# Head weights loaded in three pieces instead of two; in the gated feed-forward, the output scaling moved from VectorE to ScalarE and GpSimd, and the rounding factors made as a pair

## The chip, the cores and the metric

The kernel runs on one core of a Trainium2 chip. The metric is the device time of one execution, in microseconds; lower is better. Before the change three runs gave 1333.19, 1327.70 and 1329.84 us, median 1329.84.

## What is computed

The reference works on x (2048 tokens of width 512, in 4 sequences) and on a context of width 128. Four blocks are added to x in turn, each on a layer norm of x: a masked attention; a gated feed-forward quantized to FP8; a latent attention of 16 heads; routed experts. The change touches the second block and the preparation of the third, which shares a stage with it. Shortened:

```python
def _qlinear(qx, scale_x, scale, W, idx, out_idx=None):
    w_scale = jnp.max(jnp.abs(W[:, idx]), axis=1, keepdims=True) / FP8_MAX
    qw = _fp8(W[:, idx] / w_scale)
    return qx * scale_x @ (qw * w_scale).T * scale
...
qx, sx, sc = _reorder_quantize_x(xf, up_reorder_index)      # per-token maximum / 448, rounded to FP8
g = _qlinear(qx, sx, sc, w_gate, ...)
u = _qlinear(qx, sx, sc, w_up, ...)
t = jax.nn.silu(g) * u                                       # 1408 wide
qt, st, sct = _reorder_quantize_x(t, down_reorder_index)
y = _qlinear(qt, st, sct, w_down, down_reorder_index)
```

Each row of the down product is scaled by one factor of its token and each column by one factor of its weight row. Rounding to FP8 multiplies by 1/step, and adds and subtracts a large number; a second factor, 2^20 / step, gives the magnitudes from which that number is made. For the third block the weights of each head are folded beforehand into two matrices, "a" (512 x 64, from cqT, wqr and wq) and "b" (128 x 512, from wkv and woT), which are stored to HBM.

## The kernel before, in words

The kernel is a row of stages, each one block of instruction streams for the five engines, with semaphores between the engines and a meeting of all engines at each end. Two stages are touched.

**The quantize stage** (from about 64.5 us to 206.9 us) handles 50 items in order: 22 blocks of gate and up weights, 16 tiles of tokens, 12 pieces of the down weights. An item passes ScalarE (L529 and L530: magnitudes and scaled values), VectorE (L681 and L686: two two-input operations that round), TensorE (L618: transposes) and ScalarE again (L541: copy out of PSUM). ScalarE scales item o+1 and then copies out item o-2. There are four slots for items. At a few items VectorE first runs long maxima over many blocks (L634, L645, L639). Woven in, about one head for every 2.7 items, are the 16 heads' foldings, placed by `head_at`: at item o TensorE makes `mid` (L584, from cqT and wqr), one item later b (L590, from wkv and woT), three items after the first a (L597, from wq and mid). ScalarE and VectorE split a and b into two parts (L551, L665; L556, L669, for a only at every second head), and SyncE stores them.

SyncE carries all loads and stores in one written order. A head's weights lie in a buffer for mid and a (cqT, wqr, wq: 544 KB) and one for b (wkv, woT: 320 KB), two slots each. For head k SyncE waits for b's product of k and loads b's weights of k+2 (L473), waits for a's product of k and loads the 544 KB of k+2 (L470), waits for b's rest on VectorE and stores b (L486), and at odd k waits for a's rest (L669) and stores a (L489). TensorE waits for the 544 KB in `head_mid`.

**The gated stage** (206.9 to 372.5 us) handles 16 tiles of 128 tokens, with steps 0 to 20 on each engine. In step n VectorE rounds tile n-3 (L868, L872: both inputs in SBUF), scales gate and up of tile n out of PSUM (L877, L880: one input in PSUM), scales the output of tile n-4 out of PSUM by the token's factor and the columns' factors (L886), and takes the maximum of tile n-1 (L891) and three one-column operations on it: the step (L893), its reciprocal (L895), the product with ROUNDER (L897). Steps 4 to 15, 12 in all, hold everything. GpSimd multiplies gate by up of tile n-1 (L785, released by VectorE's L872 of that step) and adds y of tile n-4 to x (L789). ScalarE applies the two factors (L800, L801) and SiLU (L815), and copies transposes out of PSUM (L809). VectorE's L891 needs L785's product. TensorE's down product is L856; its result sits in the one bank `ps_y`.

## Time and profile before

| | |
|---|---|
| runs | 1333.19, 1327.70, 1329.84 us; median 1329.84 |
| the profiled execution | 1329.3 us, span 1327.5 us |
| quantize stage | 64.5 to 206.9 us |
| gated stage | 206.9 to 372.5 us |
| from the prepare stage to the end | 372.5 to 1327.5 us |
| whole span: PE, DVE, ACT, POOL busy | 85%, 73%, 53%, 32% |
| mean granted clock of TensorE | 0.916 of 2.4 GHz |

PE is TensorE's matmuls (PEld its weight loads), DVE VectorE, ACT ScalarE, POOL GpSimd, SP SyncE. The shares are means over stages with different limits, so they don't say what a stage waits for; for that the stretches are read one by one. L with a number is a line of the kernel. "[3.88 <-DMA x]" behind an instruction is idle time of its engine just before it, and what ended it.

### The profile page before, as it was taken

To read this page: it belongs to the slowest core of one execution; us is meant where nothing else is said; L and a number is where in the kernel's file an instruction comes from. 1 tells how busy PE (TensorE), PEld (TensorE's weight loads), DVE (VectorE), ACT (ScalarE), POOL (GpSimd) and SP (SyncE) were. 2 spreads that over 40 slices of the span, in tenths; PEclk is the share of its full clock that TensorE was granted. 3 is DMA by queue.
4 is the path that set the end of the run, shared out by engine and by line. 5 is a ranking of instruction groups with operands and counts; after the bars stand their busy time and mean duration, and the time that the engine had idled before them with its cause. 6 is when DMAs were issued, how large, how long until landed. Compare 5 with 4: busy or idle time off the path is not lost. (4 is left out here: it accounts for less than half of the span.)

```text
span 1327.5 us, 18857 instructions
## 1 busy us (share of the span) xinstructions
PE 1126.8 (85%) x5605; PEld 845.5 (64%) x5605; DVE 964.4 (73%) x1911; ACT 704.2 (53%) x1402; POOL 420.2 (32%) x390
## 2 busy tenths in 40 slices
PE   5556677988733589999999999999999999959998
PEld 1134553444222467888888888888888887737887
DVE  5888757999874267777777777777777777538886
ACT  4786675666522256656565655555556555412211
POOL 3541002454460143434333333333434333200000
PEclk9966768999775689999999999999999999979999
DMA  8555672000059955243442353332534331051001
GB/s 288 155 177 187 202 249 90 1 32 33 32 158 301 314 196 167 67 131 108 113 125 80 77 156 96 121 99 71 162 87 115 103 84 33 1 207 50 32 32 48
DMA packets 78971, 158.58 MB, mean 119 GB/s; under 512 B 9133, under 2 KB 37575, under 8 KB 78663
## 3 DMA queue, kind: packets, MB, share of 16 engines
q1 hardware_dynamic: 77159, 152.17, 37.6%
q0 software_dynamic: 1760, 5.77, 1.5%
q8 instruction: 26, 0.43, 0.1%
q14 instruction: 26, 0.21, 0.0%
HBM read 85.55 MB, written 38.81 MB: 94 GB/s over the span
## 5 line engine op out<-in xcount | busy, mean ns | idle before, releaser
L1316 POOL TENSOR_TENSOR l_prob<-l_prob,l_rinv 128x512 f32<-128x512 f32 x256 | 266.3, 1040 | 482.5 <-DVE l_rinv L1481 482.5
L1440 ACT ACTIVATE l_pT<-l_psp 128x512 fp32r<-128x512 f32 x256 | 153.3, 599 | 241.5 <-PE l_psp L1358 241.4
L1371 PE MATMUL l_psc<-l_pT,l_kv 128*128 128x512 f32 x768 | 242.4, 424 | 0.0
L1489 DVE TENSOR_REDUCE l_nmax<-l_pss 128x1 f32<-128x512 f32 x256 | 174.8, 683 | 64.2 <-PE l_pss L1351 59.9
L1493 DVE TENSOR_TENSOR l_pT<-l_psp,l_pT 128x512 fp32r<-128x512 f32 x256 | 176.5, 689 | 59.3 <-ACT l_pT L1440 58.7
L1388 PE MATMUL l_pso<-l_outw,l_cT 128*128 (+1 forms) x768 | 207.6, 394 | 3.1 <-DVE l_acc L1506 3.1
L1445 ACT ACTIVATE l_prob<-l_pss,l_nmax 128x512 f32<-128x512 f32 x256 | 175.3, 685 | 46.7 <-DVE l_nmax L1489 41.0
L1388 PEld LDWEIGHTS l_pso<-l_outw,l_cT 128*128 128x128 f32 x768 | 143.8, 188 | 38.1 <-DVE l_acc L1506 4.8
L1358 PE MATMUL l_psp<-ident,l_prob 128*128 128x128 f32 x1024 | 157.4, 276 | 10.4 <-POOL l_prob L1316 10.2
L1351 PE MATMUL l_pss<-l_kst,l_qst 128*128 128x512 f32 x512 | 161.6, 397 | 2.4 <-DMA l_kst<-l_kpair 1.2
L1358 PEld LDWEIGHTS l_psp<-ident,l_prob 128*128 128x128 f32 x1024 | 125.3, 141 | 56.0 <-POOL l_prob L1316 27.8
L1371 PEld LDWEIGHTS l_psc<-l_pT,l_kv 128*128 128x128 f32 x768 | 126.3, 191 | 11.4 <-DVE l_pT L1493 0.2
L1351 PEld LDWEIGHTS l_pss<-l_kst,l_qst 128*128 128x128 f32 x512 | 97.1, 190 | 25.8 <-ACT l_prob L1445 2.2
L1335 PE MATMUL l_psqk<-l_xT,l_aw 128*128 128x512 f32 x384 | 101.9, 402 | 1.4 <-DVE l_kpair L1470 1.4
L785 POOL TENSOR_TENSOR g_gate<-g_gate,g_up 128x1408 f32<-128x1408 f32 x16 | 50.9, 3183 | 144.2 <-DVE g_up L880 83.0
L1335 PEld LDWEIGHTS l_psqk<-l_xT,l_aw 128*128 128x128 f32 x384 | 73.9, 193 | 19.3 <-DVE l_kpair L1470 2.1
L1499 DVE TENSOR_TENSOR l_cT<-l_psc,l_cT 128x512 fp32r<-128x512 f32 x64 | 44.2, 691 | 31.7 <-ACT l_cT L1452 31.7
L1466 DVE TENSOR_TENSOR l_qst<-l_psqk,l_qst 64x512 fp32r<-64x512 f32 x64 | 44.0, 688 | 20.9 <-ACT l_qst L1418 19.9
L827 PE MATMUL g_psg<-w_guT,tokens_qT 128*128 128x512 bf16 (+1 forms) x192 | 42.2, 371 | 14.5 <-DVE g_gate L877 13.6
L1506 DVE TENSOR_TENSOR l_acc<-l_pso,l_acc 128x512 f32<-128x512 f32 x64 | 43.6, 681 | 14.3 <-PE l_pso L1388 14.3
L681 DVE SCALAR_TENSOR_TENSOR w_v<-w_big,w_v 128x512 f32<-128x512 bf16 (+1 forms) x50 | 34.1, 683 | 25.1 <-ACT w_v L530 25.0
L1707 PE MATMUL e_psh<-e_uw,e_xT 128*128 128x512 f32 x192 | 51.9, 423 | 0.0
(196 smaller groups left out, 1766.3 us busy)
## 6 DMA issues: line engine op xcount, KB each, us to landing
l_kst<-l_kpair SPq DMA_DIRECT2D x128, 256.0 KB, 4.4
l_aw<-s_a SPq DMA_DIRECT2D x32, 512.0 KB, 3.3
w_midweights<-in_head_weights SPq DMA_DIRECT2D x16, 544.0 KB, 4.3
s_b<-w_bparts SPq DMA_DIRECT2D x16, 512.0 KB, 5.3
s_xT<-p_xT SPq DMA_DIRECT2D x16, 512.0 KB, 5.9
l_xT<-s_xT SPq DMA_DIRECT2D x16, 512.0 KB, 7.2
l_outw<-s_b SPq DMA_DIRECT2D x16, 512.0 KB, 7.3
w_outweights<-in_head_weights SPq DMA_DIRECT2D x16, 320.0 KB, 4.3
```

Of the source, the lines that this page charges most:

```text
L785: pool.tensor_tensor(gate[:, m % 3, :], gate[:, m % 3, :], up[:, m % 2, :], ALU.mult).then_inc(prod_done, 1)
L1316: pool.tensor_tensor(prob[:, j % 4, :], prob[:, j % 4, :], rinv[:, j % 4:j % 4 + 1].broadcast_to([P, S]), ALU.mult).then_inc(normed, 1)
L1335: ins = pe.matmul(ps_qk[:], a_w[:, slot, x, c, :], xT[:, c, y, :], start=(c == 0 and m == 0), stop=(c == KC - 1 and m == 2))
L1351: ins = pe.matmul(ps_s[:, j % 2, :], q_st[:, pair % 2, h, t * P:(t + 1) * P], k_st[:, pair % 2, h, x, :], start=(x == 0), stop=(x == 1))
L1358: ins = pe.transpose(ps_p[:, at % 2, c * P:(c + 1) * P], prob[:, at % 4, c * P:(c + 1) * P], ident[:])
L1371: ins = pe.matmul(ps_c[:, slot, :], kv[:, x, c, :], pT[:, slot, y, c, :], start=(c == 0 and m == 0), stop=(c == TPB - 1 and m == 2))
L1388: ins = pe.matmul(ps_o[:], cT[:, slot, x, t * P:(t + 1) * P], w, start=((k, x, y) == products[0]), stop=((k, x, y) == products[-1]))
L1440: act.activation(pT[:, (at // 4) % 2, 0, :, (at % 4) * P:(at % 4 + 1) * P], ps_p[:, at % 2, :].rearrange("p (c n) -> p c n", n=P), ACT.Cop ...
L1445: act.activation(prob[:, j % 4, :], ps_s[:, j % 2, :], ACT.Exp, bias=nmax[:, j % 4:j % 4 + 1], accum_out=rsum[:, j % 4:j % 4 + 1]).then_in ...
L1489: dve.tensor_reduce(nmax[:, j % 4:j % 4 + 1], ps_s[:, j % 2, :], AX_X, ALU.max, negate=True).then_inc(max_done, 1)
L1493: dve.tensor_tensor(pT[:, slot, 1, :, cols], ps_p[:, at % 2, :].rearrange("p (c n) -> p c n", n=P), pT[:, slot, 0, :, cols].bitcast(F32), ...
L1707: ins = pe.matmul(ps_h[:, s, :], xT[:, s, c, a, :], u_w[:, c, b, :], start=(c == 0 and m == 0), stop=(c == KC - 1 and m == 2))
```

## The change

Head weights: the 544 KB load is split. `load_mid` brings cqT and wqr only (288 KB), as soon as mid's product of head k is done; `load_queries` brings wq (256 KB) with a semaphore of its own, after a's product, and TensorE waits for it ahead of a. SyncE's order for head k is now mid's load, b's load, queries' load, store of b, store of a.

Gated stage: VectorE's L886 is gone. ScalarE copies the output out of PSUM with the token's factor, first thing after its three operations on tile n-2; GpSimd multiplies it by the columns' factors, waits for itself, and adds. The steps 1/448 and 1/448/2^20 lie in a two-column tile made once by GpSimd; VectorE multiplies both by the maximum in one two-column operation and takes one two-column reciprocal.

Besides, five semaphores that outlive a stage are now cleared at the end of the program.

```diff
+            def head_columns(k, a, b):
+                return d["head_weights"][k // 2][:, (k % 2) * HEAD_WIDTH + a:(k % 2) * HEAD_WIDTH + b]
+
             def load_mid(k):
-                sp.dma_start(mid_weights[:, k % 2, :], d["head_weights"][k // 2][:, (k % 2) * HEAD_WIDTH:(k % 2) * HEAD_WIDTH + MID_WIDTH]).then_inc(mid_loaded[k % 2], 16)
+                sp.dma_start(mid_weights[:, k % 2, :QC * (P + R)], head_columns(k, 0, QC * (P + R))).then_inc(mid_loaded[k % 2], 16)
+
+            def load_queries(k):
+                sp.dma_start(mid_weights[:, k % 2, QC * (P + R):], head_columns(k, QC * (P + R), MID_WIDTH)).then_inc(wq_loaded[k % 2], 16)
...
             for k in range(2):
                 load_mid(k)
                 load_out(k)
+                load_queries(k)
             clear_stale(sp)
             for k in range(H):
                 if k + 2 < H:
+                    sp.wait_ge(mid_mm, k + 1)
+                    load_mid(k + 2)
                     sp.wait_ge(b_mm, k + 1)
                     load_out(k + 2)
                     sp.wait_ge(a_mm, k + 1)
-                    load_mid(k + 2)
+                    load_queries(k + 2)
...
             def head_queries(k):
+                pe.wait_ge(wq_loaded[k % 2], 16 * (k // 2 + 1))
                 pe.wait_ge(mid_done, k + 1)
...
         @block.gpsimd
         def _(pool):
+            pool.memset(htop_steps[:, 0:1], 1.0 / FP8_MAX).then_inc(steps_made, 1)
+            pool.memset(htop_steps[:, 1:2], 1.0 / FP8_MAX / ROUNDER).then_inc(steps_made, 1)
...
                     pool.wait_ge(y_out, m + 1)
+                    pool.tensor_tensor(y[:, m % 2, :], y[:, m % 2, :], scale_rows[:, 2 * FF:2 * FF + D], ALU.mult).then_inc(y_weighed, 1)
+                    pool.wait_ge(y_weighed, m + 1)
                     pool.tensor_tensor(x_res[:, m, :], x_res[:, m, :], y[:, m % 2, :], ALU.add).then_inc(x_done, 1)
...
@@ scalar, between the operations on tile n-2 and the first copy of transposes of tile n-3
+                if runs(n - 4):
+                    m = n - 4
+                    act.wait_ge(down_mm, m + 1)
+                    act.wait_ge(y_scaled, m + 1)
+                    after(act, x_done, m - 1)
+                    act.activation(y[:, m % 2, :], ps_y[:], ACT.Copy, scale=y_scale[:, m:m + 1]).then_inc(y_out, 1)
...
@@ vector
-                    dve.scalar_tensor_tensor(y[:, m % 2, :], ps_y[:], y_scale[:, m:m + 1], scale_rows[:, 2 * FF:2 * FF + D], ALU.mult, ALU.mult).then_inc(y_out, 1)
...
                     dve.tensor_reduce(htop[:, m % 3, 0:1], gate[:, m % 3, :], AX_X, ALU.max, apply_absolute_value=True).then_inc(htops, 1)
-                    dve.wait_ge(htops, 4 * m + 1)
-                    dve.tensor_scalar(htop[:, m % 3, 1:2], htop[:, m % 3, 0:1], 1.0 / FP8_MAX, None, ALU.mult).then_inc(htops, 1)
-                    dve.wait_ge(htops, 4 * m + 2)
-                    dve.reciprocal(htop[:, m % 3, 2:3], htop[:, m % 3, 1:2]).then_inc(htops, 1)
-                    dve.wait_ge(htops, 4 * m + 3)
-                    dve.tensor_scalar(htop[:, m % 3, 3:4], htop[:, m % 3, 2:3], ROUNDER, None, ALU.mult).then_inc(htops, 1)
+                    dve.wait_ge(htops, 3 * m + 1)
+                    dve.tensor_scalar(htop[:, m % 3, 1:3], htop_steps[:], htop[:, m % 3, 0:1], None, ALU.mult).then_inc(htops, 1)
+                    dve.wait_ge(htops, 3 * m + 2)
+                    dve.reciprocal(htop[:, m % 3, 3:5], htop[:, m % 3, 1:3]).then_inc(htops, 1)
+            dve.wait_ge(steps_made, 2)
             steps(step)
```

## Rows read from the trace of the kernel before

**Rows 1.** Windows by stretch: us, busy us and count per engine, clock, DMA share.

```profile
93.90:125.40 31.50, 18.50 (x101) 14.56 (x100) 31.19 (x37) 22.33 (x43) 5.14 (x5) 0.72 0.61 199
125.40:206.90 81.50, 53.58 (x275) 40.13 (x274) 51.87 (x79) 59.20 (x114) 2.93 (x1) 0.67 0.67 225
206.90:372.50 165.60, 136.80 (x736) 64.93 (x736) 145.15 (x144) 96.50 (x97) 72.48 (x32) 0.95 0.09 29
```

**Rows 2.** Waits, 125.4 to 206.9: us in total, times, longest.

```profile
PE w_psm L584 <- DMA w_midweights<-in_head_weights: 21.0, 8, 4.2
ACT w_mid L546 <- PE w_psm L584: 7.7, 5, 2.4
```

**Rows 3.** Waits of SyncE's queue, 125.4 to 206.9.

```profile
SPq L470 <- PE w_psa L597: 39.2, 8, 7.2
```

**Rows 4.** Timeline from 139: start us, us, engine, line, instruction, idle before.

```profile
139.19 1.54 PE L584 MATMUL w_psm<-w_midweights 128*128 128x64 f32 x6 [3.88 <-DMA w_midweights<-in_head_weights]
...
142.23 0.63 PE L618 MATMUL w_pst<-ident_b,w_q 128*128 128x128 bf16 x4
...
142.66 2.02 PE L590 MATMUL w_psb<-w_outweights 128*128 128x512 f32 x2
...
152.18 0.33 SPq L486 DMA_DIRECT2D s_b<-w_bparts  x1
152.25 0.60 ACT L541 ACTIVATE tokens_qT<-w_pst 128x512 bf16<-128x512 bf16 x1 [3.41 <-PE w_pst L618]
...
157.70 0.33 SPq L470 DMA_DIRECT2D w_midweights<-in_head_weights  x1
...
162.18 1.42 PE L584 MATMUL w_psm<-w_midweights 128*128 128x64 f32 x6 [4.03 <-DMA w_midweights<-in_head_weights]
```

**Rows 5.** DMA issues, 64.5 to 206.9: count, KB each, median us to landing.

```profile
w_midweights<-in_head_weights SPq DMA_DIRECT2D x16, 544.0 KB, 4.3
```

**Rows 6.** Timeline of one full step of the gated stage, from 274.

```profile
274.37 1.63 DVE L872 SCALAR_TENSOR_TENSOR g_hq<-g_big,g_gate 128x1408 bf16<-128x1408 bf16 x1
...
276.07 3.18 POOL L785 TENSOR_TENSOR g_gate<-g_gate,g_up 128x1408 f32<-128x1408 f32 x1 [4.04 <-DVE g_hq L872]
...
277.64 1.61 DVE L880 TENSOR_TENSOR g_up<-g_psu,scale_rows 128x1408 f32<-128x1408 f32 x1
...
279.17 0.74 DVE L886 SCALAR_TENSOR_TENSOR g_y<-g_psy,g_yscale,scale_rows 128x512 f32<-128x512 f32 x1
279.83 1.61 DVE L891 TENSOR_REDUCE g_htop<-g_gate 128x1 f32<-128x1408 f32 x1
...
281.47 0.15 DVE L893 TENSOR_SCALAR g_htop<-g_htop 128x1 f32<-128x1 f32 x1
281.66 0.16 DVE L895 RECIPROCAL g_htop<-g_htop 128x1 f32<-128x1 f32 x1
...
281.94 1.63 DVE L868 SCALAR_TENSOR_TENSOR g_gate<-g_big,g_gate 128x1408 f32<-128x1408 bf16 x1
```

**Rows 7.** Timeline near 220, VectorE's one-element product beside GpSimd.

```profile
220.07 3.17 POOL L785 TENSOR_TENSOR g_gate<-g_gate,g_up 128x1408 f32<-128x1408 f32 x1 [1.57 <-DVE g_up L880]
...
221.48 0.15 DVE L893 TENSOR_SCALAR g_htop<-g_htop 128x1 f32<-128x1 f32 x1
```

**Rows 8.** Timeline near 387, VectorE's four-element operation beside GpSimd.

```profile
386.46 1.26 POOL L1026 TENSOR_TENSOR p_kv<-p_kv,p_rot 128x512 f32<-128x512 f32 x1
...
386.76 0.98 DVE L1079 TENSOR_SCALAR p_vareps<-p_mv 128x4 f32<-128x4 f32 x1
```

**Rows 9.** Timeline of the gated stage's end, from 359.

```profile
359.22 2.57 POOL L789 TENSOR_TENSOR x_res<-x_res,g_y 128x512 f32<-128x512 f32 x1 [4.95 <-DVE g_y L886]
...
360.71 2.57 DVE L872 SCALAR_TENSOR_TENSOR g_hq<-g_big,g_gate 128x1408 bf16<-128x1408 bf16 x1
...
367.64 2.55 PE L856 MATMUL g_psy<-w_dT,g_hqT 128*128 128x512 bf16 x11 [0.58 <-ACT g_hqT L809]
...
371.05 1.26 POOL L789 TENSOR_TENSOR x_res<-x_res,g_y 128x512 f32<-128x512 f32 x1 [3.83 <-DVE g_y L886]
```

More of the change, by code:

```diff
@@ L392, in stage_quantize @@
         mid_loaded = [sem(f"w_mid_loaded{s}") for s in range(2)]
+        wq_loaded = [sem(f"w_wq_loaded{s}") for s in range(2)]
         out_loaded = [sem(f"w_out_loaded{s}") for s in range(2)]
@@ L467, in load_scales @@
                 sp.dma_start(scale_rows[:], scale_dram.rearrange("(o c) p -> o (c p)", o=1).broadcast_to([P, (N + KC) * P])).then_inc(rows_loaded, 16)
+            def head_columns(k, a, b):
+                return d["head_weights"][k // 2][:, (k % 2) * HEAD_WIDTH + a:(k % 2) * HEAD_WIDTH + b]
             def load_mid(k):
-                sp.dma_start(mid_weights[:, k % 2, :], d["head_weights"][k // 2][:, (k % 2) * HEAD_WIDTH:(k % 2) * HEAD_WIDTH + MID_WIDTH]).then_inc(mid_loaded[k % 2], 16)
+                sp.dma_start(mid_weights[:, k % 2, :QC * (P + R)], head_columns(k, 0, QC * (P + R))).then_inc(mid_loaded[k % 2], 16)
+            def load_queries(k):
+                sp.dma_start(mid_weights[:, k % 2, QC * (P + R):], head_columns(k, QC * (P + R), MID_WIDTH)).then_inc(wq_loaded[k % 2], 16)
             def load_out(k):
-                sp.dma_start(out_weights[:, k % 2, :], d["head_weights"][k // 2][:, (k % 2) * HEAD_WIDTH + MID_WIDTH:(k % 2 + 1) * HEAD_WIDTH]).then_inc(out_loaded[k % 2], 16)
+                sp.dma_start(out_weights[:, k % 2, :], head_columns(k, MID_WIDTH, HEAD_WIDTH)).then_inc(out_loaded[k % 2], 16)
             for k in range(2):
@@ L727, in stage_quantized_gated @@
         hqT = sb("g_hqT", [P, 2, FC, P], BF16)
-        htop = sb("g_htop", [P, 3, 4])
+        htop = sb("g_htop", [P, 3, 5])
+        htop_steps = sb("g_htopsteps", [P, 2])
         y_scale = sb("g_yscale", [P, NT])
@@ L751, in stage_quantized_gated @@
         y_out = sem("g_y_out")
+        y_weighed = sem("g_y_weighed")
+        steps_made = sem("g_steps_made")
         x_done = sem("g_x_done")
@@ L796, in step @@
                     m = n - 2
-                    act.wait_ge(htops, 4 * m + 4)
+                    act.wait_ge(htops, 3 * m + 3)
                     after(act, hrounded, m - 1)
-                    act.activation(big[:, m % 2, :], gate[:, m % 3, :], ACT.Abs, scale=htop[:, m % 3, 3:4]).then_inc(hbig, 1)
-                    act.activation(gate[:, m % 3, :], gate[:, m % 3, :], ACT.Copy, scale=htop[:, m % 3, 2:3]).then_inc(hscaled, 1)
+                    act.activation(big[:, m % 2, :], gate[:, m % 3, :], ACT.Abs, scale=htop[:, m % 3, 4:5]).then_inc(hbig, 1)
+                    act.activation(gate[:, m % 3, :], gate[:, m % 3, :], ACT.Copy, scale=htop[:, m % 3, 3:4]).then_inc(hscaled, 1)
                     act.activation(y_scale[:, m:m + 1], htop[:, m % 3, 1:2], ACT.Copy, scale=out_scale[:, m:m + 1]).then_inc(y_scaled, 1)
@@ L880, in step @@
                     dve.tensor_tensor(up[:, n % 2, :], ps_u[:].rearrange("p b n -> p (b n)")[:, :FF], scale_rows[:, FF:2 * FF], ALU.mult).then_inc(up_out, 1)
-                if runs(n - 4):
-                    m = n - 4
-                    dve.wait_ge(down_mm, m + 1)
-                    dve.wait_ge(y_scaled, m + 1)
-                    after(dve, x_done, m - 1)
-                    dve.scalar_tensor_tensor(y[:, m % 2, :], ps_y[:], y_scale[:, m:m + 1], scale_rows[:, 2 * FF:2 * FF + D], ALU.mult, ALU.mult).then_inc(y_out, 1)
                 if runs(n - 1):
@@ L1884, in __init__, with sem @@
         self.nc, self.held, self.used = nc, ExitStack(), []
+        self.lasting, self.shared = ExitStack(), []
+    def sem(self, name):
+        self.shared.append(self.lasting.enter_context(self.nc.semaphore(name)))
+        return self.shared[-1]
     def run(self, build, *args):
@@ L1901, in _ @@
             def _(sp):
-                clear(sp, self.used)
+                clear(sp, self.used + self.shared)
         self.held.close()
+        self.lasting.close()
 def program(nc, d, out):
@@ L1923, in program @@
             with ExitStack() as first:
-                sb1, _, sem1 = ring(first, nc)
+                sb1, _, _ = ring(first, nc)
                 tok = {"sum": sb1("tok_sum", [P, NT]), "neg_mean": sb1("tok_negmean", [P, NT]), "sq": sb1("tok_sq", [P, NT])}
@@ L1934, in program @@
                     with ExitStack() as loads:
-                        sb_in, _, sem_in = ring(loads, nc)
-                        w_in = weight_buffers(sb_in, sem_in)
+                        sb_in, _, _ = ring(loads, nc)
+                        w_in = weight_buffers(sb_in, stages.sem)
                         stages.run(stage_masked_attention, d, x_res, mean, rstd, ident, tok, w_in)
@@ L1944, in program @@
                         stages.run(stage_quantize, d, scr, x_res, rstd, tok, w_guT, w_dT, scale_rows, ident_b, qT, out_scale, w_in)
-                    h_in = head_buffers(sb1, sem1)
+                    h_in = head_buffers(sb1, stages.sem)
                     stages.run(stage_quantized_gated, d, x_res, w_guT, w_dT, scale_rows, ident_b, qT, out_scale,
```

## The prediction

> **What bounds the kernel now.** I read the page first and then cut the span at the stages, because the change touches two of them and the page's shares mix all six. The windows [rows 1] give three stretches that matter. From 93.90 to 125.40 VectorE is busy 31.19 of 31.50 us: it is the bound (two 4.4 us maxima fall there), and nothing that helps another engine shortens this stretch. From 125.40 to 206.90 nobody is full: TensorE 53.58, VectorE 51.87, ScalarE 59.20 of 81.50 us. From 206.90 to 372.50, the gated stage, VectorE has 145.15 of 165.60, the rest lying in its start and its end. So one stretch waits for something that is no engine; the waits name it [rows 2]: TensorE stood 21.0 us, in 8 times, for the 544 KB of mid's weights, and ScalarE 7.7 us directly behind that for mid's product; the rest of ScalarE's idle time (81.50 - 59.20 = 22.3 in all) is copies out of PSUM that came late. SyncE's own waits [rows 3] say why the weights are late: it stood 39.2 us, in 8 times, at the load's issue, waiting for a's product.
>
> The gated stage's full steps repeat exactly [rows 6]. I read one as a chain, from the start of L872 at 274.37: L880 at 277.64, L886 at 279.17, L891 at 279.83, L893 at 281.47, L895 at 281.66, L868 at 281.94 and, 1.66 later (L868 takes 1.63, then 0.03), L872 again: 283.60. The step is 9.23 us, without a gap on VectorE. GpSimd's L785 ends at 276.07 + 3.18 = 279.25, 0.6 ahead of L891.
>
> **Part 1, the loads.** Removed: the wait for a's product ahead of mid's load. What it becomes: SyncE reaches the new load when it is done with head k-1, so after the store of b of k-1 (k odd) or the store of a (k even), mid's product of k being long done. An example [rows 4]: for head 11 the load was issued at 157.70, and TensorE began at 162.18, after 4.03 us idle, so it was ready at 158.15. The store of b of head 8 went out at 152.18; the new load follows it, at about 152.6, 5.1 us sooner. 4.5 us after its issue (162.18 - 157.70; the median landing is 4.3 [rows 5], for 544 KB, and now it is 288) it is there at 157.1, a us before TensorE asks. By the same reading 8 of 8 waits go for loads on the old time line. Even heads have the least room: their load comes behind a store of a of 512 KB, and I allow 0.3 us of new waits for each of four.
>
> What is late next: SyncE's order. One more issue of 0.33 us per head [rows 4] is little on an engine that waited 39.2 us. Bytes are unchanged; DMA is busy 0.67 of the stretch, 0.67 x 81.5 = 55 us, so it allows a stretch of 68 us at 0.8. wq's part comes after a's product of k and is wanted 5 items later, more than mid's was.
>
> What the gain is: bound from above by ScalarE. It has 59.2 us of work, and the 3.41 us that it stood at 152.25 [rows 4] come from VectorE's 6 us maximum and stay: 62.6, a gain of 18.9. Bound by TensorE: its granted clock is 0.67 of 2.4 GHz there [rows 1]. At the lower level mid, a and one item's transposes take 142.66 - 139.19 = 3.47 us and b 2.02 [rows 4]; with 1.7 more items at 0.63 a head costs 6.6, and 9 heads 59, with the stand at VectorE's maximum 63: the same gain, 19. Two engines with 63 us each, both in order and waiting for each other item by item, don't both run full. I take off a tenth of a head's time for each of the 9 heads, 6 us, a choice and not a reading: **13 us**. The lower end is what ScalarE lost directly, 7.7 us [rows 2], less 1.2 of new waits: 6. The upper end is 19. Before 125.40 I count 0: VectorE is full from 93.90, and what would come sooner ahead of that would wait for it there.
>
> **Part 2, the gated stage.** Removed from VectorE, per full step: L886's slot, 279.83 - 279.17 = 0.66, and L897, (281.94 - 281.66) - 0.08 = 0.20, where 0.08 is the time between a short operation and the next that doesn't wait for it. That would be 0.86. But two things come late instead.
>
> First, L785. Without L886 VectorE is at L891 at 279.17, and the product is there at 279.25; with 0.04 to notice, L891 starts at 279.29. Of 0.86 there stays 0.74.
>
> Second, GpSimd's added work. It has 72.48 of 165.60 us [rows 1] and gets 16 products of 128x512, 1.26 us each as its add of that size [rows 9]: 20 us, room enough. It matters when they run. The product goes 279.20 to 280.47 right behind L785 (y from ScalarE is ready: 0.60 us for such a copy [rows 4], in its idle time, 96.50 of 165.60 being busy), the add with 0.05 of wait 280.54 to 281.81. Today the add follows L886 and is over by 279.17 + 0.74 + 1.26 and the hand-over, about 281.3, before L893. Now it lies beside the two-column product (L893's place, 279.29 + 1.64 = 280.93) and L868's place (281.20). What happens in such an overlap, the trace shows. L872 took 2.57 us at 360.71 [rows 9], not 1.63, and ended 1.49 after GpSimd's add did (359.22 + 2.57 = 361.79): a VectorE operation with two SBUF inputs waits until GpSimd's is over. And a short one: L1079, four elements a partition, took 0.98 at 386.76 and ended at 387.74, with GpSimd's L1026 (to 387.72) [rows 8]. Against it L893 with one element ran its 0.15 us at 221.48 in the middle of L785 (220.07 to 223.24) [rows 7].
>
> So two cases, and they differ by what two elements do. If they wait like four: two-column product over at 281.83, reciprocal 281.87, L868 at 281.95, where it is today: the step stays at 9.24, gain 0. If they don't wait, like one: L868 stands from 281.20 to 281.81, ends 1.49 later, 283.30, and L872 starts at 283.33 instead of 283.60: gain 0.27 a step, 12 x 0.27 = 3.2 us. Two is even and laid out as four are, so I take the first, at three in four.
>
> The Trainium skill settles the same question from its side: in "Vector Engine (DVE) Microarchitecture Reference", section "5.1 Performance modes — why throughput varies by op and dtype", an operation of one source with two elements per partition in SBUF runs in the mode that uses both ports; and in "SBUF — State Buffer", section "Who interferes with whom", such an operation and a GpSimd one exclude each other for a whole instruction, whichever began first. By it the step would be 9.24. The trace agrees for four elements (0.98 us, ending with GpSimd's) and shows nothing for two.
>
> The rest of the stage, in the first case. Start: in step 1 the two-column product stands behind L785, from 221.48 to 223.26 [rows 7], 1.78 of which 0.2 is made up at once; steps 1 to 3 have no L886 and win 0.2 each by L897: +1.1 in all. End: the last tile's chain is today 372.31 - 370.19 = 2.12 us from the end of L856 to the end of the add [rows 9]; it becomes copy 0.60, product 1.27, add 1.27 and some 0.2 between, 3.3: +1.2. ScalarE's copies stand ahead of the transposes' copies in its order, and the last steps' product stands behind the add once more: +0.7. Full steps 12 x 0.01. Sum: **+3 us**. In the second case: -0.8, -3.2, +1.6: -2.4. The two memsets run while VectorE waits for the stage's first product; the clearing of five semaphores is one or two instructions at the end, under 0.2.
>
> **Sum.** 1329.3 (span 1327.5 and 1.8 around it) - 13 + 3 = 1319.3. The profiled execution lies 0.5 below the median, so about 1319.5 as a median.
>
> **Rivals.**
> 1. Two elements don't wait. Speaks for it: rows 7; against: rows 8. 1329.3 - 13 - 2.4 = 1314.
> 2. The port exclusion doesn't bite at all, the add slipping ahead or sharing: 12 x 0.74 = 8.9 and 0.8 won, 1.2 lost: 1329.3 - 13 - 8.5 = 1308. Only a GpSimd product well under 0.7 us would do that; its add of the size never is.
> 3. The loads bring little: TensorE at the lower clock and the even heads' loads behind 512 KB stores become the bound, gain 6, so 1329.3 - 6 + 3 = 1326. For it: clock 0.67, DMA 0.67; against: 5 us of lead for odd heads.
> 4. Slower than before: GpSimd's two operations meet L872 too. If product and add take each 0.7 us more beside VectorE than 1.26 (its L789 took 2.57 once, rows 9), the add ends at 283.2, L868 and all behind it start 1.4 later, 12 x 1.4 = 17 us against 13 + a start and end of 3: 1329.3 - 13 + 3 + 17 = 1336. It decides from 0.4 us more for each. Against it: L891, beside which they run, has one input, and L789 beside it takes 1.27 today.
>
> **How the numbers follow.** Forecast 0.55, rival 1 0.18, rival 2 0.05, rival 3 0.17, rival 4 0.05. Time 1319.5. The forecast's own range is 1313 to 1327 (gain 6 to 19). The range over the cases, leaving out rival 2's end and rival 4: 1308 to 1328. 0.5% is 6.6 us, about what a measurement of this kernel tells from no change: faster means below 1323.2. The forecast has three in four of its mass there (gain above 9.7 in part 1), rivals 1 and 2 nearly all: 0.42 + 0.17 + 0.05 and a little of rival 3: 0.67. Same 0.28, slower 0.05.
>
> **What would show it.** Part 1 is right if TensorE's wait for mid's weights falls below 3 us after 125, and the quantize stage ends 10 to 16 us sooner; wrong if the wait goes and the stage hardly moves (then ScalarE or the clock bound it). Part 2 is right if full steps stay at 9.2 us and the two-column product shows about 1.0 us for its 0.15; wrong if it shows 0.2 (rival 1: steps of 8.96, L868 at 2.2) or if steps are 8.5 (rival 2). A stage longer than 170 us is rival 4.

## The result, and the profile after

The changed kernel takes 1317.9 us (median of 6 runs, 1312.12 to 1319.83) against 1331.22 for the kernel before (6 runs): ratio 0.9895, interval 0.9870 to 0.9919. It is faster by 1%, 13 us, and the time lies in the range given. The two terms of which the sum was made are both off, and in opposite directions. I cut both spans at the same events (SyncE's first load of head weights, TensorE's first gate product, GpSimd's last add, the start of the prepare stage):

| us | before | after | difference | predicted |
|---|---|---|---|---|
| first load of head weights to first gate product | 142.50 | 121.52 | -21.0 | -13 |
| first gate product to last add | 165.19 | 172.29 | +7.1 | +3 |
| ahead of it; prepare stage to the end | 64.62; 954.35 | 65.15; 955.70 | +0.5; +1.35 | 0 |
| span | 1327.5 | 1315.5 | -12.0 | -10 |

**The quantize stage.** The windows of the changed kernel, cut where those of [rows 1] are (length, then busy us and count of PE, PEld, DVE, ACT and POOL, granted clock, DMA share, GB/s):

```profile
94.50:126.00 31.50, 19.27 (x108) 14.37 (x106) 31.29 (x38) 24.61 (x47) 5.14 (x5) 0.68 0.63 213
126.00:186.40 60.40, 41.10 (x267) 30.70 (x267) 51.16 (x79) 54.93 (x109) 3.84 (x1) 0.75 0.82 285
```

The first stretch is unchanged, VectorE is full in it as before. The second, in which nobody was full, shrinks from 81.50 to 60.40 us, and ScalarE is now busy 54.93 of 60.40. Its count in the first stretch rose from 43 to 47 and its work from 22.33 to 24.61: 2.3 us of its work moved ahead into the stretch that VectorE bounds. The waits of 125 to 187 (us in total, times, longest) say what is left:

```profile
ACT tokens_qT L551 <- PE w_pst L629: 4.1, 1, 4.1
...
PE w_psm L594 <- DMA w_midweights<-in_head_weights: 2.7, 3, 1.2
```

TensorE's 21.0 us at mid's weights [rows 2] are 2.7, and ScalarE's only long stand is the one behind VectorE's 6 us maximum: 54.93 + 4.1 = 59.0 of 60.40. And in SyncE's queue the wait for a's product, which no longer holds mid's load, fell from 39.2 [rows 3]:

```profile
SPq L477 <- PE w_psa L608: 12.2, 5, 4.0
```

**The gated stage.** A full step in the timeline of the changed kernel (start us, us, engine, line, instruction, idle time before; it answers to [rows 6]):

```profile
251.66 1.28 POOL L806 TENSOR_TENSOR g_y<-g_y,scale_rows 128x512 f32<-128x512 f32 x1
251.74 1.62 DVE L910 TENSOR_REDUCE g_htop<-g_gate 128x1 f32<-128x1408 f32 x1
...
253.02 1.27 POOL L808 TENSOR_TENSOR x_res<-x_res,g_y 128x512 f32<-128x512 f32 x1
253.39 0.92 DVE L912 TENSOR_SCALAR g_htop<-g_htopsteps,g_htop 128x2 f32<-128x2 f32 x1
254.34 0.17 DVE L914 RECIPROCAL g_htop<-g_htop 128x2 f32<-128x2 f32 x1
254.42 1.62 DVE L893 SCALAR_TENSOR_TENSOR g_gate<-g_big,g_gate 128x1408 f32<-128x1408 bf16 x1
...
257.74 0.69 ACT L835 ACTIVATE g_y<-g_psy,g_yscale 128x512 f32<-128x512 f32 x1 [0.18 <-PE g_psy L881]
...
263.68 1.62 DVE L893 SCALAR_TENSOR_TENSOR g_gate<-g_big,g_gate 128x1408 f32<-128x1408 bf16 x1
```

GpSimd's add ends at 253.02 + 1.27 = 254.29, VectorE's two-column product at 253.39 + 0.92 = 254.31. This product of two elements per partition stood behind the add. The step is 263.68 - 254.42 = 9.26 us, before it was 9.23: of the 0.86 us taken from VectorE nothing is left. The start and the end of the stage carry the loss; which part of it is the change's own, the experiments say. At the start the same product stands behind the long product of gate and up, which ends at 200.45 + 3.16 = 203.61, where [rows 7] shows a one-element product running through:

```profile
200.45 3.16 POOL L802 TENSOR_TENSOR g_gate<-g_gate,g_up 128x1408 f32<-128x1408 f32 x1 [1.58 <-DVE g_up L905]
201.86 1.77 DVE L912 TENSOR_SCALAR g_htop<-g_htopsteps,g_htop 128x2 f32<-128x2 f32 x1
...
208.45 0.23 DVE L912 TENSOR_SCALAR g_htop<-g_htopsteps,g_htop 128x2 f32<-128x2 f32 x1
```

The third row is the same instruction with GpSimd idle: 0.23. The end, in the changed kernel's timeline, answers to [rows 9]:

```profile
341.55 2.15 POOL L806 TENSOR_TENSOR g_y<-g_y,scale_rows 128x512 f32<-128x512 f32 x1 [3.92 <-ACT g_y L835]
342.62 2.57 DVE L897 SCALAR_TENSOR_TENSOR g_hq<-g_big,g_gate 128x1408 bf16<-128x1408 bf16 x1
343.78 2.52 POOL L808 TENSOR_TENSOR x_res<-x_res,g_y 128x512 f32<-128x512 f32 x1
344.03 4.67 PE L881 MATMUL g_psy<-w_dT,g_hqT 128*128 128x512 bf16 x11 [0.58 <-ACT g_hqT L828]
...
351.32 4.23 PE L881 MATMUL g_psy<-w_dT,g_hqT 128*128 128x512 bf16 x11 [0.58 <-ACT g_hqT L828]
355.59 0.69 ACT L835 ACTIVATE g_y<-g_psy,g_yscale 128x512 f32<-128x512 f32 x1 [4.33 <-PE g_psy L881]
356.36 1.26 POOL L806 TENSOR_TENSOR g_y<-g_y,scale_rows 128x512 f32<-128x512 f32 x1 [4.25 <-ACT g_y L835]
357.70 1.26 POOL L808 TENSOR_TENSOR x_res<-x_res,g_y 128x512 f32<-128x512 f32 x1
```

From the down product's end to the last add it is now copy, product, add: 358.96 - 355.55 = 3.41 us instead of 2.12. And the last down product took 4.23 us where before it took 2.55 [rows 9]; the one ahead of it 4.67 against 3.67 in the timeline of before:

```profile
361.42 3.67 PE L856 MATMUL g_psy<-w_dT,g_hqT 128*128 128x512 bf16 x11 [0.58 <-ACT g_hqT L809]
```

### The profile page after: what moved, and what is told of

It reads as the page before. It is cut to its first block and busy times, and to the rows that moved or that the text cites. A ratio compares the mean times of both kernels' runs of the same rounds, so it can differ in the third digit from the quotient of the medians.

```text
span 1315.5 us, 18886 instructions
## 1 busy us (share of the span) xinstructions
PE 1120.0 (85%) x5605; PEld 839.9 (64%) x5605; DVE 963.5 (73%) x1879; ACT 712.5 (54%) x1418; POOL 441.9 (34%) x408
## 5 line engine op out<-in xcount | busy, mean ns | idle before, releaser
L802 POOL TENSOR_TENSOR g_gate<-g_gate,g_up 128x1408 f32<-128x1408 f32 x16 | 50.9, 3182 | 66.5 <-DVE g_hq L897 56.0
L629 PE MATMUL w_pst<-ident_b,w_q 128*128 128x128 bf16 x196 | 24.0, 269 | 42.3 <-DVE w_q L697 42.2
L629 PEld LDWEIGHTS w_pst<-ident_b,w_q 128*128 128x128 bf16 x196 | 18.4, 129 | 58.6 <-DVE w_q L697 35.7
```

The lines of the kernel that those rows point to most:

```text
L802: pool.tensor_tensor(gate[:, m % 3, :], gate[:, m % 3, :], up[:, m % 2, :], ALU.mult).then_inc(prod_done, 1)
```

## The experiments

Each kernel was run beside the kernel before on the same chip; ratios are to that kernel, with 95% intervals. The kernel before had medians of 1329.1, 1331.58 and 1330.89 us beside the experiments, so ratios are to be compared and not medians. The lengths come from one profiled execution each, and they scatter: the six kernels with the changed quantize stage as it is (changed, loads_only, singles, no_weigh, pair_y, after_warm) have 120.9 to 124.6 us for it, 122.7 in the mean. So a single pair of lengths is good to some 2 us either way. "End" is from VectorE's first rounding (L868, L893 in the changed kernel) of tile 13 to GpSimd's last add, "mid waits" are TensorE's for mid's weights in the whole quantize stage.

| kernel | median us | ratio | quantize | mid waits | gated | step | end |
|---|---|---|---|---|---|---|---|
| before | 1331.22 | 1 | 142.50 | 29.7 | 165.19 | 9.23 | 25.8 |
| changed | 1317.9 | 0.9895 (0.9870 to 0.9919) | 121.52 | 2.7 | 172.29 | 9.26 | 30.4 |
| loads_only | 1312.67 | 0.9870 (0.9845 to 0.9896) | 124.63 | 6.6 | 167.48 | 9.23 | 28.6 |
| gated_only | 1333.98 | 1.0043 (1.0025 to 1.0060) | 140.76 | 27.3 | 171.98 | 9.27 | 30.4 |
| singles | 1310.15 | 0.9854 (0.9823 to 0.9885) | 123.89 | 5.0 | 164.21 | 8.99 | 28.0 |
| split_late | 1323.07 | 0.9950 (0.9930 to 0.9969) | 128.75 | 16.0 | 171.39 | 9.26 | 30.4 |
| no_weigh | 1303.28 | 0.9787 (0.9752 to 0.9823) | 120.93 | 3.1 | 159.19 | 8.58 | 25.8 |
| pair_y | 1312.65 | 0.9859 (0.9826 to 0.9893) | 121.68 | 6.3 | 168.96 | 9.11 | 28.4 |
| mid_first | 1311.29 | 0.9841 (0.9815 to 0.9867) | 121.28 | 0.3 | 167.22 | 8.99 | 30.6 |
| warm | 1307.45 | 0.9811 (0.9786 to 0.9836) | 121.67 | 1.6 | 162.18 | 8.98 | 26.5 |
| queries_first | 1314.67 | 0.9887 (0.9852 to 0.9921) | 124.55 | 9.7 | 167.99 | 9.23 | 27.9 |
| after_warm | 1313.94 | 0.9875 (0.9839 to 0.9912) | 123.59 | 5.4 | 168.93 | 9.26 | 27.5 |

### The two halves alone

loads_only is the kernel before with the changed quantize stage, gated_only the kernel before with the changed gated stage; each has its part of the diff above and nothing of the other.

> The three loads per head of the change, the gated stage as before. Theory: the quantize stage was held by the time at which the load of mid's weights was issued, and once that goes ScalarE bounds it; the stage shrinks by 21 us as in the changed kernel (142.5 to 121.5), the gated stage keeps its 165.2 us within 1 us (steps of 9.23), the time is 1331.2 - 21 = 1310 us, so it is faster than the changed kernel by about 7. Rival: the stage's gain came partly from TensorE's clock in that one execution (0.75 against 0.67) and is 13 to 16 us in another; then 1315 to 1318 us.

> The gated stage of the change, the loads as before. Theory A: GpSimd's add holds the two-element product in every full step (0.92 us for 0.23), steps of 9.26, and the stage's start and end are longer by the order of the work, 1.3 and 1.9 us; what the changed kernel lost beyond that (3.5 us) is TensorE's lower clock in three groups of matmuls. Then the stage has 168.5 us where the clock is as before and 172.3 where it is as in the changed kernel; the time is 1334.5 to 1338.5 us. Rival: with y on ScalarE and GpSimd the stage gains as its instruction count on VectorE says, 12 x 0.74 = 9 us, when the quantize stage ahead of it is not changed: 1322 us.

The loads alone give all of the gain and more, 1.3%; the gated change alone makes the kernel slower, by 0.43%, with an interval that excludes no change. The two add up to -0.87% against the -1.05% (0.81 to 1.30) of the changed kernel. The stage lengths separate clearly: with the new loads 120.9 to 124.6, without 140.8 and 142.5. The mean of the six, 122.7, against 141.6 is a gain of 18.9 us; the 21.0 of the first pair of profiles are at its upper end, and loads_only's own 17.9 and its 1.30% (17 us, interval 14 to 21) are below it. The expected 21 us and 1310 us were read from that one pair. In the same way gated_only's 0.43% is 5.7 us (3.3 to 8.0), less than the +7.1 of the first pair; its time, 1333.98, lies just under the 1334.5 to 1338.5 expected. By the medians the change had better left its second half out; the intervals of loads_only and of the changed kernel overlap, that of gated_only decides it.

### Do two elements wait for GpSimd where one doesn't?

singles takes from the changed kernel only the pair's product; the two-column reciprocal stays:

```diff
-                    dve.tensor_scalar(htop[:, m % 3, 1:3], htop_steps[:], htop[:, m % 3, 0:1], None, ALU.mult).then_inc(htops, 1)
+                    dve.tensor_scalar(htop[:, m % 3, 1:2], htop[:, m % 3, 0:1], 1.0 / FP8_MAX, None, ALU.mult)
+                    dve.tensor_scalar(htop[:, m % 3, 2:3], htop[:, m % 3, 0:1], 1.0 / FP8_MAX / ROUNDER, None, ALU.mult).then_inc(htops, 1)
```

> The changed kernel, the two-element product replaced by two one-element products in a row, one reciprocal of two elements as in the change. Theory: it is the number of elements that makes the product wait for GpSimd. Each product then takes 0.15 us beside GpSimd's add, and the next two-input rounding (both inputs in SBUF) waits for the add instead: it shows about 2.1 us for its 1.62, and the step is 8.95 to 9.0 instead of 9.26; in the first steps the 1.77 us stall is gone. The stage is shorter by 12 x 0.3 + 1.3 = 5 us and the time 1313 us. Rival 1: any short VectorE operation waits for GpSimd's reading operation here; then the products take 0.9 us and nothing is won. Rival 2: nothing waits for the port, the product of two elements is slow by itself; then the roundings keep 1.62 us and steps are 8.6.

Its timeline, the same place in a full step:

```profile
252.51 1.27 POOL L808 TENSOR_TENSOR x_res<-x_res,g_y 128x512 f32<-128x512 f32 x1
252.89 0.15 DVE L912 TENSOR_SCALAR g_htop<-g_htop 128x1 f32<-128x1 f32 x1
252.96 0.14 DVE L913 TENSOR_SCALAR g_htop<-g_htop 128x1 f32<-128x1 f32 x1
253.14 0.17 DVE L915 RECIPROCAL g_htop<-g_htop 128x2 f32<-128x2 f32 x1
253.22 2.03 DVE L893 SCALAR_TENSOR_TENSOR g_gate<-g_big,g_gate 128x1408 f32<-128x1408 bf16 x1
```

Two one-element products and even the reciprocal over two run in the middle of GpSimd's add at 0.14 to 0.17. The wait moves to the next operation, L893 (2.03 for its 1.62, ending 1.47 after the add), where it costs 0.41 instead of 0.69. The step is 8.99 instead of 9.26, and the stand at the stage's start is gone: the first rounding of tile 0 comes 20.23 us after the first gate product, against 22.12 in the changed kernel and 19.98 before. The stage is 8.1 us shorter than with the pair, where 5 were expected: 1.9 at the start, 3.8 from tile 0's first rounding to tile 13's (0.7 in the second step, then 9.26 - 8.99 = 0.27 a full step), and 2.4 at the end. The last are TensorE's clock and not the pair: the last two down products took 4.02 + 2.55 us here and 4.67 + 4.23 in the changed kernel. So one operation of two columns, which saves an instruction on paper, costs 5.7 us ahead of the end.

One rival to the number of elements stands. The pair took its factor from a column of a tile, while the single products have a constant as factor. [Rows 8] speak against it, since the four-element operation that waited has a constant too, but no run has two elements with a constant.

### Is it GpSimd's extra operation that eats VectorE's gain?

no_weigh leaves GpSimd's product out of the changed kernel, so its output lacks the columns' factors of the down product:

```diff
-                    pool.tensor_tensor(y[:, m % 2, :], y[:, m % 2, :], scale_rows[:, 2 * FF:2 * FF + D], ALU.mult).then_inc(y_weighed, 1)
-                    pool.wait_ge(y_weighed, m + 1)
```

> The changed kernel without GpSimd's product of y with the columns' factors (the output lacks these factors); the add follows the gate-up product at once. Theory: the loss in a full step is only the time for which GpSimd still reads SBUF when VectorE comes to its two-element product. The add is then over at 3.20 + 1.27 = 4.47 us behind the end of the rounding, before the product's place at 4.93; the product takes 0.23 us or less, and a full step 8.49 to 8.58 instead of 9.26. Rival: ScalarE's copy of y or the longer order of TensorE holds the step; then it stays above 8.8.

pair_y puts L886 of the kernel before back on VectorE and takes ScalarE's copy and GpSimd's product out, with the pair and the new loads kept.

> The changed kernel with y scaled by VectorE as before the change; only the pair of factors from one two-element product and one reciprocal stays of the gated change, and the split loads. Theory: GpSimd's add is over before the two-element product here (281.3 against 281.47 in the step read before), so the product takes 0.2 us, and a full step 9.23 - 0.20 = 9.03; the product of step 1 still stands behind the gate-up product, 1.8 us. The gated stage is 164 to 165 us, the time 1311 us. Rival: two elements always cost 0.9 us; then steps are 9.9 and the time 1321.

The timelines of the two, no_weigh first:

```profile
256.54 1.29 POOL L806 TENSOR_TENSOR x_res<-x_res,g_y 128x512 f32<-128x512 f32 x1
256.63 1.62 DVE L908 TENSOR_REDUCE g_htop<-g_gate 128x1 f32<-128x1408 f32 x1
258.29 0.23 DVE L910 TENSOR_SCALAR g_htop<-g_htopsteps,g_htop 128x2 f32<-128x2 f32 x1
...
258.63 1.62 DVE L891 SCALAR_TENSOR_TENSOR g_gate<-g_big,g_gate 128x1408 f32<-128x1408 bf16 x1
```

```profile
261.11 1.27 POOL L806 TENSOR_TENSOR x_res<-x_res,g_y 128x512 f32<-128x512 f32 x1 [0.73 <-DVE g_y L903]
262.59 0.23 DVE L910 TENSOR_SCALAR g_htop<-g_htopsteps,g_htop 128x2 f32<-128x2 f32 x1
```

Without the product GpSimd's add ends at 257.83, under the maximum, before the pair is reached: pair 0.23, step 8.58. That is 9.23 less 0.65, and about what the removals were priced at (0.74). 9.26 - 8.58 = 0.68 us a step is the price of 1.27 us of GpSimd's work, off the critical path by its own busy time, paid wholly in VectorE's waiting. In pair_y the add ends at 262.38, before the pair as well: 0.23, step 9.11. Here the pair is worth 0.12 a step; I had expected a step of 9.03, as for a product of 0.15, and two elements cost 0.08 more than one even alone. The stage, 168.96, is 4 to 5 us longer than the 164 to 165 expected: the pair still costs at the start (22.70 us to the first rounding, against 19.98 before), and the last two down products took 4.43 + 4.24. Beside the pair, moving the output's scaling away from VectorE was therefore worth nothing, 9.11 with it at home and 9.26 away. With two single products the gated change does pay in the full step: 8.99 against the 9.23 of before.

### Why did the loads bring 21 us and not 13?

split_late loads mid's part where the whole was loaded before, after a's product, so that only the size of the transfer is changed:

```diff
-                    sp.wait_ge(mid_mm, k + 1)
-                    load_mid(k + 2)
                     sp.wait_ge(b_mm, k + 1)
                     load_out(k + 2)
                     sp.wait_ge(a_mm, k + 1)
+                    load_mid(k + 2)
                     load_queries(k + 2)
```

> The changed kernel, but mid's load is issued where it was before, after a's product, with the load of wq right behind it: the split without the earlier issue. Theory: the time of issue is what counts. The load of 288 KB lands up to 1 us before the one of 544 KB did, TensorE's waits for it after 125 us fall from 21 only to 12 to 16 us, and the quantize stage wins 3 to 7 us of the 21: 1317.9 + 16 = 1334 us. Rival: the size is what counts; the waits vanish and the stage keeps its 121.5 us.

The stage is 128.75, 13.8 us shorter than before: most of the gain stays although the loads go out as late as they did. This was not expected. The DMA issues of this kernel, and TensorE's waits in its stage:

```profile
w_midweights<-in_head_weights SPq DMA_DIRECT2D x16, 288.0 KB, 3.2
w_midweights<-in_head_weights SPq DMA_DIRECT2D x16, 256.0 KB, 3.6
```

```profile
PE w_psm L593 <- DMA w_midweights<-in_head_weights: 16.0, 8, 3.8
```

Each load lands 1.1 us sooner (4.3 of [rows 5] against 3.2). TensorE had waited 12 times in the stage of before: 12 x 1.1 = 13.2, and the waits fell by 29.7 - 16.0 = 13.7, the stage by 13.8. The numbers fit a latency that comes back whole, once for each head that waits, with no slack to take a part of it. They are totals, not a reading head by head: 8 heads still wait here, 2.0 us each, where 12 waited 2.5. The timeline of the kernel before suggests why there is no slack. The first row of it is that of [rows 4] at 139.19; these follow:

```profile
140.53 1.91 PE L597 MATMUL w_psa<-w_mid,w_midweights 128*128 128x64 f32 x8
...
142.47 0.33 SPq L470 DMA_DIRECT2D w_midweights<-in_head_weights  x1
...
147.24 0.88 PE L584 MATMUL w_psm<-w_midweights 128*128 128x64 f32 x6 [1.76 <-DMA w_midweights<-in_head_weights]
```

At 139.19 mid of head k had waited for its load. a of head k-1 stands behind it in TensorE's order and so is late too; the load for head k+1 waits for that a (142.47, 0.03 after its end), and mid of k+1 waits for the load (147.24). The wait feeds itself: late mid, late a, late load, late mid. A round is as long as the load's way plus what stands in it, whatever the other engines could do.

queries_first tests that. It is the kernel before, its loads unsplit and issued behind a's product as ever, with one reorder in TensorE's instructions of an item:

```diff
+                if (k := head_at(o - 3)) is not None:
+                    head_queries(k)
                 if (k := head_at(o)) is not None:
                     head_mid(k)
                 if (k := head_at(o - 1)) is not None:
                     head_out(k)
-                if (k := head_at(o - 3)) is not None:
-                    head_queries(k)
```

> The kernel before the change with one edit: in TensorE's order at an item, a's product of head k stands ahead of mid's product of head k+1 (10 of 15 pairs fall on one item) instead of behind it. Loads, sizes and SyncE's order are as before. Theory (a loop): mid of k+1 waits for its load, a of k stands behind it, and the load of k+2 waits for a of k, so each late load makes the next one late; whatever cuts the time once wins it at every head. That is why the split at the old time of issue, with a landing 1.1 us sooner (3.2 for 4.3), won 14 us and not the 3 to 7 I expected of it. Then here the loads go out sooner by the wait itself at those 10 heads, the waits after 120 us fall from 24 to under 14 us, and the quantize stage (140.8 to 142.5) loses 6 to 12 us; time 1320 to 1325. Rival (the size alone, by the traffic of the queue): the order changes nothing in the landing, waits stay at 20 to 24 us and the time at 1330.

Its windows and TensorE's waits for mid's weights:

```profile
94.00:125.50 31.50, 19.83 (x113) 15.03 (x110) 31.25 (x38) 24.27 (x47) 7.12 (x6) 0.73 0.66 213
125.50:186.00 60.50, 39.64 (x260) 29.64 (x258) 49.88 (x77) 54.49 (x108) 2.94 (x1) 0.81 0.83 276
```

```profile
PE w_psm L584 <- DMA w_midweights<-in_head_weights: 9.7, 6, 2.2
```

The stage is 124.55, 18 us shorter, more than the 6 to 12 that I had expected; the waits are a third of before. The time, 0.9887, is 15 us less (10 to 20), where 1320 to 1325 us had been expected and 1314.67 came. So the order of two products is enough: with 544 KB that land in 4.6 us the stage is as short as with the split. This is what the loop foretells, and the rival, by which the waits would have stayed at 20 to 24 us, is out. How much is the feedback is not shown apart: the reorder also brings a's product itself forward, and TensorE's granted clock in the second stretch was 0.81, where it was 0.67 before and 0.75 in the changed kernel. The same end, ScalarE busy 54.49 of 60.50, is reached with one exchanged pair of statements as with three loads per head. What bounds the stage now is the other half of the question.

mid_first has singles' products and issues mid's load of k+3 in SyncE's iteration k behind the store of b, ahead of the store of a (the load of k+2 at the head of the iteration is left for k = 0 alone), so that even heads' loads no longer lie behind 512 KB:

```diff
-                    sp.wait_ge(mid_mm, k + 1)
-                    load_mid(k + 2)
+                    if k == 0:
+                        sp.wait_ge(mid_mm, k + 1)
+                        load_mid(k + 2)
...
+                if k + 3 < H:
+                    sp.wait_ge(mid_mm, k + 2)
+                    load_mid(k + 3)
                 if k % 2:
                     sp.wait_ge(a_lo, k // 2 + 1)
```

> The kernel with two one-element products, and SyncE's order changed: mid's load of head k+3 is issued behind the store of b of head k, ahead of the wait for a's rest and a's store. Theory: the 5 to 6.6 us for which TensorE still waits for mid's weights come from loads that stand behind a's store; they fall below 1 us and the quantize stage, 121.5 to 124.6 us with the split, ends 1 to 3 us sooner; time 1308 us. Rival: ScalarE bounds the stage and nothing but the wait changes: 1310 us, as with the products alone.

```profile
126.00:186.20 60.20, 39.39 (x260) 28.80 (x259) 50.12 (x77) 54.23 (x108) 3.45 (x3) 0.77 0.82 282
```

The waits fell to 0.3, and the stage is 121.28, against 121.52 in the changed kernel with 2.7 us of waits and 123.89 in singles with 5.0. With a scatter of 120.9 to 124.6 neither number decides between my theory, 1 to 3 us to be won, and its rival, that ScalarE bounds the stage and nothing is won. The time gives the theory no support: 0.9841 beside singles' 0.9854, with intervals that overlap, and 1311.29 us for the 1308 expected. ScalarE was busy 54.23 us of 60.20 and stood 4.1 more at VectorE's maximum, so at most 1.9 us of this stretch were left to win.

### TensorE's clock at the stage's end

The end of the stage is 4.6 us longer in the changed kernel, and 2.68 of that is two down products at a lower clock (4.67 + 4.23 against 3.67 + 2.55). after_warm adds to the changed kernel 36 matmuls whose results nobody reads, at TensorE's idle places in steps 15 to 18 (10 and 6 ahead of the first transposes at n = 16 and 17, 5 between the transposes of n = 15 to 18):

```diff
+            def idle_matmuls(count):
+                pe.wait_ge(gate_out, NT)
+                for _ in range(count):
+                    pe.matmul(ps_g[:, 0, :], qT[:, 0, 0, :], w_guT[:, 0, :512], start=True, stop=True)
```

> The changed kernel with nothing but the 36 idle matmuls at the end of the gated stage. Theory: of the 4.6 us by which the stage's end is longer in the changed kernel than before (30.4 for 25.8), 2.7 are TensorE's lower level in the last two down products, the rest is the order of the work. With all of them at the upper level the end takes 26.5 to 27.5 us, the stage 168.5 to 169 instead of 172, and the time is 1314.5. Rival: the end is longer by the order alone; then it stays at 30 us.

Windows of the changed kernel and of after_warm (clock third from the right):

```profile
345.00:350.00 5.00, 4.15 (x18) 1.62 (x16) 0.18 (x1) 1.26 (x2) 1.80 (x2) 0.66 0.00 0
350.00:355.00 5.00, 4.02 (x13) 1.57 (x14) 0.00 (x0) 0.83 (x2) 2.03 (x2) 0.68 0.00 0
```

```profile
345.00:350.00 5.00, 4.37 (x27) 2.11 (x27) 0.83 (x1) 2.01 (x3) 3.10 (x2) 0.94 0.00 0
350.00:355.00 5.00, 2.63 (x13) 0.99 (x11) 0.00 (x0) 1.18 (x2) 2.37 (x3) 1.00 0.00 0
```

The last two down products took 2.59 and 2.55 us, 3.8 less than in the changed kernel, and the end is 27.5 instead of 30.4, 3.0 less: the clock's price comes back, and no more. The time (0.9875) can't be told from that of the changed kernel (0.9895) by the intervals. And a caution belongs to it: with the order of before the end was 25.8, 28.6 and 27.9 in three executions (before, loads_only, queries_first), with the changed gated stage 30.4 three times (changed, gated_only, split_late), and without the pair 28.0 and 30.6 (singles, mid_first). The down products say how to part the two. With the order of before they run at the lower clock too, in the next-to-last one of loads_only and of queries_first:

```profile
343.79 4.88 PE L867 MATMUL g_psy<-w_dT,g_hqT 128*128 128x512 bf16 x11 [0.58 <-ACT g_hqT L820]
```

```profile
344.09 4.23 PE L856 MATMUL g_psy<-w_dT,g_hqT 128*128 128x512 bf16 x11 [0.58 <-ACT g_hqT L809]
```

Their last two take 8.7 and 8.5 us together, those of pair_y 8.7 and of the changed kernel 8.9, those of the kernel before 6.2. So the 2.68 us are the luck of the one execution of before and not a cost of the change. Taken out of the end, the last two down products leave 19.4 to 19.9 us in the four kernels with L886's work on VectorE (before, loads_only, queries_first, pair_y), and 21.4 to 22.3 in the seven with GpSimd's product. The change's own share of the 4.6 us is thus about 2, as predicted (1.9). no_weigh, without the product, has 19.3.

### All of it together

warm is mid_first with the same 36 matmuls.

> The kernel of mid_first with idle matmuls in the last steps of the gated stage (36 in all, into a bank that nobody reads any more), where TensorE has no gate and up products left and its granted clock falls to 0.65. Theory: the down products of the last two tiles then run at the upper level (2.55 us instead of 4.0 to 4.7), and the stage's end, 28 to 30 us from the rounding of tile 13, is 2 to 3 us shorter: 1306 us. Rival: the chain from the roundings over the copies to the adds sets the end, the matmuls lie beside it or the idle ones stand in its way: no change or 1 us longer.

1307.45 us, ratio 0.9811 (0.9786 to 0.9836): the fastest kernel that computes everything, 22 to 28 us faster than before and faster than the changed kernel, whose interval lies wholly above its own. Its gated stage, 162.18, is the shortest with GpSimd's product in it; the last three down products take 2.55 each. Against mid_first the stage wins 5.0, of which 4.0 at its end, and the median 3.8 (2 to 3 at the end and 1306 us were expected), but the two intervals still overlap.

## Why the prediction was right and where it failed

**The bound and the mechanism of part 1: right.** The waits for mid's weights went, as the chain from SyncE's queue to TensorE had promised: 21.0 to 2.7, under the 3 named. That nothing changes up to 125.40 in length is right too.

**The size of part 1: too small, 21 for 13 in the first pair of profiles.** That one is outside the bound of 18.9 too, but the mean of six executions, 18.9, is at the bound, and loads_only's time gives 17 us (14 to 21). The forecast of 13 is below all of them. Two steps failed, read from the first pair. "I take off a tenth of a head's time for each of the 9 heads, 6 us, a choice and not a reading": in place of the 6 us the windows show 60.40 - 54.93 - 4.1 = 1.4 us in which ScalarE neither worked nor stood at VectorE's maximum. The engines, in order and waiting for each other item by item, did let the bounding one run nearly full. "Before 125.40 I count 0": the stretch kept its length, but ScalarE did 2.3 us more of its work in it. Work that an engine can do while another bounds is taken out of the next stretch, where it bounds itself. 62.6 as predicted, less 4.3 us of ScalarE's work no longer in the stretch (59.20 to 54.93, 2.3 of it seen moved ahead; where the other 2.0 went I did not trace), plus 0.7 (4.1 for 3.41), plus 1.4 is 60.4. TensorE, for which 63 us had been worked out at a clock of 0.67, was at 0.75 and no bound: it was busy 41.10 us where it had been 53.58.

**The reading of the late loads: right, but half of it.** "SyncE's own waits say why the weights are late" followed one direction, from a's product to the load. It did not ask what had made a's product late. Had it, split_late's 13.8 and queries_first's 18 us would have been within reach, in the timeline right behind the first of [rows 4]. The example of head 11 was right in kind: with a lead of 5.1 us the waits of 21.0 us were nearly gone. The 1.2 us of new waits were 2.7, in other executions of the same loads up to 6.6, and no run shows what they cost. Rival 3, a gain of 6 because TensorE's clock or the stores bind, is out: the smallest gain with the new loads was 16.

**Part 2, the full step: right, 9.26 for 9.24.** By the prediction's last sign a stage of 172.29 us, longer than 170, would be rival 4; the full steps of 9.26, 0.03 above those of before, say that it isn't. The pair took 0.92 (about 1.0 predicted) and ended with GpSimd's add; no_weigh at 8.58 shows the 0.65 that the removals are worth undisturbed; singles at 8.99 and L893 at 2.03 is what rival 1 had forecast for a product that doesn't wait (8.96 and 2.2). Rival 1's condition is false for two elements: they wait as four do [rows 8], and one does not [rows 7]. Rival 2, with no exclusion at all, fell to the same row. Rival 4's overlap with L872 shows only at the stage's end, where GpSimd's product and add took 2.15 and 2.52 us beside a VectorE operation of 2.57; in full steps they took 1.28 and 1.27.

The Trainium skill, "SBUF — State Buffer", section "Who interferes with whom", has such operations exclude each other for a whole instruction, and "Vector Engine (DVE) Microarchitecture Reference", section 5.1, puts a product of two elements from one SBUF source among those that use both ports. The trace agrees: 0.92 and 1.77 us beside GpSimd, 0.23 alone.

**Part 2, the start and the end: +6.8 for +3.0 in the first pair of profiles.** gated_only's time says 5.7 us for the whole of part 2 (3.3 to 8.0). Start +2.1 for +1.1: the stand behind L802 was priced right (1.77), of which 1.25 stayed, and 0.85 came with the first gate product, which took 4.84 us instead of 4.01; that one took 4.01, 3.43 and 4.47 in the three kernels with the gated stage of before, so I don't count it to the change. End +4.6 for +1.9, of which about 2 are the change's: the chain behind the last down product was right (+1.29 for +1.2), 0.58 lie ahead of the next-to-last down product, against 0.7 allowed, and 2.68 are TensorE's lower clock, a term that was not in the sum. It came with the order of before as well (loads_only, queries_first), so it is not the change's. [Rows 9] held a down product at 2.55 and I took it as its price, though the product before it took 3.67.

**The sum.** -13 + 3 = -10 of span stood against -21.0 + 7.1 + 0.5 + 1.35 = -12.0: the two errors, 8 us one way and 4 the other, partly cancel, and that is luck. By the times of the halves run alone it is -17 and +6, so the errors are 4 and 3. The 1.35 us behind the gated stage, where nothing was changed, I did not explain; other kernels have 950.8 to 957.9 there, and it is within that scatter.

## What to carry to other kernels

When a queue waits for an engine, ask what made that engine late: if it is a wait for the same queue, the stall can feed itself, and swapping two instructions can be worth as much as a new scheme of transfers. Work handed to GpSimd is not free because GpSimd is idle: beside a VectorE operation that excludes it, it is paid for in VectorE's time, so look at which instruction it will lie beside, and prefer there one-element or PSUM-reading forms. And time the halves of a change apart: this one hid a loss of 0.4% behind a gain of 1.3%.

## What the chip showed beside this

A one-element product (0.15) and a reciprocal over two elements (0.17) run in the middle of GpSimd's 1.27 us add, while a two-element product waits it out and ends 0.02 us after it. A long operation that waited ends 1.47 us after GpSimd's, 0.15 less than its own 1.62. A 288 KB load landed in 3.2 us where a 544 KB one took 4.2 to 4.6; in the eight kernels that issue it early it took 4.2 to 5.0, and why is not shown. TensorE's eleven down products took 2.55 us at a granted clock of 1.00, the 2.4 GHz level, and 4.2 to 4.9 where the stretch of the product itself was granted 0.50 to 0.60, behind stretches in which TensorE had little to do (1.54 us of 330 to 335 and 2.14 us of 340 to 345 in the changed kernel); the matmuls that nobody reads brought them back to 2.55 to 2.59.
